# Down and output projections as three fp32r products of high and low halves

**Profiler page.** How to read it: one execution, slowest core, us unless ns; L and a number is a source line. 1 busy time by engine, 2 the same in 40 slices (tenths; PEclk the granted TensorE clock), 3 DMA queues, 4 the chain that set the end, 5 groups by cost and what they waited for, 6 DMA issues and landing times. The chain is left out here.

```text
span 5133.6 us, 181222 instructions
## 1 busy us (share of the span) xinstructions
PE 5019.6 (98%) x74904; PEld 4094.3 (80%) x74904; DVE 3367.3 (66%) x8313; ACT 2914.6 (57%) x7589; POOL 2610.9 (51%) x2308
## 2 busy tenths in 40 slices
PE   6999999999999999999999999999999999999998
PEld 5887888878888788887887878888887888878787
DVE  6557676666766567666676666766667676676765
ACT  4556555565655566555655556555565555565554
POOL 5446554455645456454464544645546455464543
PEclk9999999999999999999999999999999999999999
DMA  2211112121111211112111111201111012111110
GB/s 83 99 70 54 60 36 68 47 66 48 40 63 47 69 45 40 64 54 65 42 63 40 63 55 43 71 32 63 55 54 60 32 63 68 41 60 56 40 51 18
DMA packets 51408, 281.07 MB, mean 55 GB/s; under 512 B 5280, under 2 KB 22688, under 8 KB 33696
## 3 DMA queue, kind: packets, MB, share of 16 engines
q1 hardware_dynamic: 39840, 252.69, 13.5%
q0 software_dynamic: 10752, 16.78, 1.8%
HBM read 249.01 MB, written 28.84 MB: 54 GB/s over the span
## 5 line engine op out<-in xcount | busy, mean ns | idle before, releaser
L1501 POOL TENSOR_TENSOR q_lo<-q_mix,q_hi 128x512 fp32r<-128x512 f32 x512 | 672.0, 1313 | 1367.6 <-ACT q_hi L985 1367.5
L998 ACT ACTIVATE probs<-bank_S,neg_max 128x512 f32<-128x512 f32 x1024 | 699.3, 684 | 796.7 <-DVE neg_max L1231 640.8
L1231 DVE TENSOR_REDUCE neg_max<-bank_S 128x1 f32<-128x512 f32 x1024 | 694.9, 686 | 363.4 <-PE bank_S L715 361.1
L713 PE MATMUL bank_S<-k_hi,q_lo 128*128 128x512 f32 x2048 | 872.0, 426 | 7.5 <-POOL q_lo L1501 5.5
L715 PE MATMUL bank_S<-k_hi,q_hi 128*128 128x512 f32 x2048 | 804.4, 393 | 0.2 <-issue 0.2
L714 PE MATMUL bank_S<-k_lo,q_hi 128*128 128x512 f32 x2048 | 804.3, 393 | 0.0
L730 PEld LDWEIGHTS bank_M<-mixer_n,probs 64*64 64x64 f32 x32768 | 530.2, 135 | 171.9 <-issue 148.5
L1496 POOL TENSOR_TENSOR q_mix<-q_rope,w_pre 128x256 f32<-128x256 f32 x1024 | 634.2, 647 | 45.3 <-POOL q_lo L1501 0.9
L730 PE MATMUL bank_M<-mixer_n,probs 64*64 64x64 f32 x32768 | 597.0, 221 | 18.8 <-DVE att L1291 14.5
L1527 POOL TENSOR_TENSOR l_probs<-l_probs,l_inv 128x1024 f32<-128x1024 f32 (+1 forms) x256 | 436.9, 1707 | 223.8 <-DVE l_inv L1334 222.0
L1057 ACT ACTIVATE l_probs<-l_probs,l_least 128x256 f32<-128x256 f32 (+1 forms) x1024 | 480.0, 472 | 85.4 <-DVE l_least L1314 83.3
(11 more groups left out here) (142 smaller groups left out, 10085.7 us busy)
## 6 DMA issues: line engine op xcount, KB each, us to landing
w_qkv_hi<-split_qkv SPq DMA_DIRECT2D x30, 1536.0 KB, 6.7
w_qkv_lo<-split_qkv SPq DMA_DIRECT2D x30, 1536.0 KB, 6.3
w_hi<-split SPq DMA_DIRECT2D x30, 1408.0 KB, 6.1
w_lo<-split SPq DMA_DIRECT2D x30, 1408.0 KB, 8.5
w<-in_w SPq DMA_DIRECT2D x32, 768.0 KB, 4.2
w_o<-in_w_o SPq DMA_DIRECT2D x32, 512.0 KB, 5.1
x_in<-in_x POOLq DMA_DIRECT2D x16, 512.0 KB, 4.5
out_y<-in_x SPq DMA_DIRECT2D x16, 512.0 KB, 7.7
```

The lines of the kernel that those rows point to most:

```text
L713: mm(bank[k][:], q_lo[q], k_hi[:, s, :], start=(s == 0), stop=False)
L998: fn(probs[:, n % PB, :], bank[k][:], ACT.Exp, bias=neg_max[:, n % 2:n % 2 + 1], accum_out=row_sum[:, n % 4:n % 4 + 1]).then_inc(emptied[k ...
L1231: v.tensor_reduce(neg_max[:, n % 2:n % 2 + 1], bank[k][:], AX.X, ALU.max, negate=True)\
L1501: g.tensor_tensor(q_lo[:, c % QB], q_mix[:], q_hi[:, c % QB].bitcast(F32), ALU.subtract)\
```

**Timings so far.**

| | before |
|---|---|
| median of 3 runs | 5149.01 us (5140.02 to 5149.17) |
| profiled execution's own time | 5135.53 us |
| its span in the profile | 5133.6 us |
| TensorE matmul busy | 5019.6 us (98%), 74904 matmuls |
| VectorE busy | 3367.3 us (66%) |
| ScalarE busy | 2914.6 us (57%) |
| GpSimd busy | 2610.9 us (51%) |
| granted TensorE clock, mean | 0.997 |
| moved by DMA | 281.07 MB, mean 55 GB/s |

**Reference program.**

```python
def _layer(x, wqkv, qs, ksc, wo, lg, lb, w1, b1, w2, b2):   # the gate; twice per sequence
    q, k, v = split(shift_token(x) @ wqkv)                   # 8 heads of 64
    o = local_attention(rotary(l2norm(q) * qs), rotary(l2norm(k) * ksc), v)
    x = x + o @ wo                                           # output projection, 512 -> 256
    h = layernorm(shift_token(x)) * lg + lb
    a, g = split(h @ w1 + b1)                                # up, 256 -> 2 x 682
    x = x + (a * gelu(g)) @ w2 + b2                          # down projection, 682 -> 256
    return x

xn = layernorm(x)
s = talking_heads_attention(xn)                              # 16 heads, mixed before and after the softmax
x = x + s * silu(gate(xn))
```

**Change tried.** The gated hidden values and the local attention's output are split into a high half (rounded to fp32r) and a low half (the rest). `out_proj` and `down` call `split_mm`, which the other projections use already. A new step `hide` does the split of the hidden values on ScalarE and GpSimd. `w_o` and `w_2` are split on the chip in the first sequence, stored to DRAM and streamed back as halves; they share one region, `w_1_hi` shares the region of `w_qkv_lo`, and several activations move into regions that others used. All three orders are written anew.

```diff
@@ join_steps
         steps += [("join", l, t) for t in range(TW)] + [("weigh", l, u) for u in range(TW * QUADS)]
+        steps += [("hide", l, i) for i in range(HC)]
@@ ORDER, FIRST_ORDER, LAST_ORDER (all three new; one stretch of ORDER)
-h_turn.0 scores.27 scores.28 expand.15 part.15 mixers.13 up.0.0 expand.16 up.0.1 mix.13 up.0.2 up.0.3 up.0.4
-up.0.5 scores.29 part.16 expand.17 part.17 scores.30 mixers.14 down.0.0 down.0.1 down.0.2 down.0.3
+up.0.0 mixers.14
+up.0.1 hide.0.0 hide.0.1 up.0.2 part.16 up.0.3 hide.0.2 hide.0.3 up.0.4 up.0.5 hide.0.5 hide.0.4 scores.30 expand.17
+mix.14 scores.31 scores.32 mixers.15 down.0.0 down.0.1 down.0.2 down.0.3
...
@@ tiles
-        w_o = sb("w_o", [INNER // P, D])
-        w_1_hi = sb("w_1_hi", [KC, UP], F32R)
-        w_2 = sb("w_2", [HC, D])
+        raw_qkv_at, raw_qkv = area("raw_qkv", [KC, 3 * INNER])
+        w_qkv_lo, w_1_hi = over("w_qkv_lo", raw_qkv_at, [KC, 3 * INNER]), over("w_1_hi", raw_qkv_at, [KC, UP])
+        out_w_at, out_w = area("out_w", [2, HC, D])
+        w_o_hi, w_2_hi = over("w_o_hi", out_w_at, [INNER // P, D]), over("w_2_hi", out_w_at, [HC, D])
...
-        hidden = att[:, 0:HC, :]
+        hidden_hi = over("hidden_hi", att_at, [HC, N])
...
-        w_qkv_lo = over("w_qkv_lo", l_probs_at, [KC, 3 * INNER])
+        hidden_lo = over("hidden_lo", l_probs_at, [HC, N])
-        o_locT = sb("o_locT", [4, P])
+        o_locT_hi, o_locT_lo = (over(name, shared_at + 4 * j * INNER, [4, P]) for name, j in (("o_locT_hi", 6), ("o_locT_lo", 7)))
-        midT = sb("midT", [N + 1])
+        midT = over("midT", shared_at + 4 * 4 * INNER, [N + 1], F32)
@@ sync: weight streams (from the second sequence on)
             def qkv(step, l, t):
+                sp.wait_ge(filled["F2"], now.fill(step, "F2"))
+                if not now.first:
+                    sp.dma_start(w_1_hi[:].bitcast(F32), split_1[l, 0]).then_inc(w_1_loaded, 16)
...
             def out_proj(step, l, t):          # after the last one of a layer
-                    sp.dma_start(w_o[:], a["w_o"][(l + 1) % LAYERS]).then_inc(w_o_loaded, 16)
+                        sp.dma_start(w_2_hi[:].bitcast(F32), split_2[l, 0]).then_inc(w_2_loaded, 16)
+                        sp.dma_start(w_2_lo[:].bitcast(F32), split_2[l, 1]).then_inc(w_2_loaded, 16)
             def up(step, l, i):                # after the last one of a layer
-                    sp.dma_start(w_1_hi[:].bitcast(F32), split_1[(l + 1) % LAYERS, 0]).then_inc(w_1_loaded, 16)
+                        sp.dma_start(w_qkv_lo[:].bitcast(F32), split_qkv[(l + 1) % LAYERS, 1]).then_inc(qkv_lo_loaded, 16)
             def down(step, l, t):              # after the last one of a layer
-                    sp.dma_start(w_2[:], a["w_2"][(l + 1) % LAYERS]).then_inc(w_2_loaded, 16)
+                        sp.dma_start(w_o_hi[:].bitcast(F32), split_o[(l + 1) % LAYERS, 0]).then_inc(w_o_loaded, 16)
+                        sp.dma_start(w_o_lo[:].bitcast(F32), split_o[(l + 1) % LAYERS, 1]).then_inc(w_o_loaded, 16)
@@ tensor
                 for c in range(4):
-                    last = mm(bank["F3"][:, 0:D], o_locT[:, c, :], w_o[:, c, :], start=(c == 0), stop=(c == 3))
+                    last = split_mm(bank["F3"][:, 0:D], (o_locT_hi[:, c, :], o_locT_lo[:, c, :]), (w_o_hi[:, c, :], w_o_lo[:, c, :]),
+                                    c == 0, c == 3)
             def down(step, l, t):
-                pe.wait_ge(emptied[banks_of(("up", l, HC - 1))[0]], now.fill(("up", l, HC - 1), banks_of(("up", l, HC - 1))[0]))
+                pe.wait_ge(hidden_lo_done, now.at(hidden_lo_done, HC * (l + 1)))
...
-                    last = mm(bank[k][:, 0:D], hidden[:, i, t * P:(t + 1) * P], w_2[:, i, :],
-                              start=(i == 0), stop=(i == HC - 1))
+                    last = split_mm(bank[k][:, 0:D], (hidden_hi[:, i, rows], hidden_lo[:, i, rows]), (w_2_hi[:, i, :], w_2_lo[:, i, :]),
+                                    i == 0, i == HC - 1)
@@ scalar
+            def local_values(step, l, u):
...
+                fn(o_locT_hi[:, 2 * quad:2 * quad + 2, :], bank[LOCAL][:, 0:2 * P].rearrange("p (c i) -> p c i", c=2), ACT.Copy)\
+                    .then_inc(o_hi_done, 1)
             def half_turn(step, l):
+                fn(midT[:, 0:1], eps[:, 0:1], ACT.Copy, scale=0.0)
             def up(step, l, i):
                 if i >= 2:
-                    act.wait_ge(emptied[banks_of(("up", l, i - 2))[0]], now.fill(("up", l, i - 2), banks_of(("up", l, i - 2))[0]))
+                    act.wait_ge(hidden_lo_done, now.at(hidden_lo_done, HC * l + i - 1))
+            def hide(step, l, i):
+                k = banks_of(("up", l, i))[0]
+                act.wait_ge(emptied[k], now.fill(("up", l, i), k))
+                fn(hidden_hi[:, i, :], gelu[:, i % 2, :], ACT.Copy).then_inc(hidden_hi_done, 1)
@@ vector
             def local_values(step, l, u):
-                v.tensor_copy(o_locT[:, 2 * quad:2 * quad + 2, :],
-                              bank[LOCAL][:, 0:2 * P].rearrange("p (c i) -> p c i", c=2)).then_inc(emptied[LOCAL], 1)
+                dve.wait_ge(o_hi_done, now.at(o_hi_done, TW * QUADS * l + u + 1))
+                pairs = slice(2 * quad, 2 * quad + 2)
+                v.tensor_tensor(o_locT_lo[:, pairs, :], bank[LOCAL][:, 0:2 * P].rearrange("p (c i) -> p c i", c=2),
+                                o_locT_hi[:, pairs, :].bitcast(F32), ALU.subtract).then_inc(emptied[LOCAL], 1)
             def up(step, l, i):
-                v.scalar_tensor_tensor(hidden[0:m, i, :], bank[ka][0:m, :], b_1[l][0:m, b:b + 1], gelu[0:m, i % 2, :],
+                v.scalar_tensor_tensor(gelu[0:m, i % 2, :], bank[ka][0:m, :], b_1[l][0:m, b:b + 1], gelu[0:m, i % 2, :],
@@ gpsimd
+            def hide(step, l, i):
+                pool.wait_ge(hidden_hi_done, now.at(hidden_hi_done, HC * l + i + 1))
+                g.tensor_tensor(hidden_lo[:, i, :], gelu[:, i % 2, :], hidden_hi[:, i, :].bitcast(F32), ALU.subtract)\
+                    .then_inc(hidden_lo_done, 1)
```

More of the change, by code:

```diff
@@ L125 @@
 ORDER = """
[L126 to L140, removed]
@@ L156 @@
-project.3 talk_k talk_q down.1.0 down.1.1 talk_v down.1.2 down.1.3
+expand.0 part.0 expand.1 qkv.0.0 join.0.0 part.1 scores.0 scores.1 qkv.0.1 scores.2 expand.2 bound q_turn.0.0 mixers.0
+join.0.1 part.2 k_turn.0.0 expand.3 qkv.0.2 q_turn.0.1 k_turn.0.1 scores.3 scores.4 part.3 mix.0 join.0.2 mixers.1
+expand.4 qkv.0.3 part.4 q_turn.0.2 mix.1 scores.5 join.0.3 mixers.2 k_turn.0.2 scores.6 scores.7 expand.5 mix.2
+sigmoid.0 part.5 expand.6 q_turn.0.3 k_turn.0.3 mixers.3 scores.8 part.6 local_scores.0.0 scores.9 mix.3
@@ new lines @@
+local_scores.0.1 weigh.0.0 scores.10 expand.7 mixers.4 values.0 sigmoid.1 part.7 local_scores.0.2 scores.11 p_turn.0.0
+weigh.0.1 mix.4 weigh.0.2 mixers.5 scores.12 sigmoid.2 expand.8 local_values.0.0 part.8 p_turn.0.1 expand.9 scores.13
+silu mix.5 sigmoid.3 gated p_turn.0.2 local_values.0.1 mixers.6 part.9 local_scores.0.3 scores.14 scores.15
+out_proj.0.0 mix.6 store expand.10 mixers.7 local_scores.0.4 weigh.0.3 scores.16 scores.17 part.10 mix.7 expand.11
+local_scores.0.5 scores.18 weigh.0.4 weigh.0.5 p_turn.0.3 local_values.0.2 mixers.8 values.1 local_scores.0.6
@@ new lines @@
+up.0.1 hide.0.0 hide.0.1 up.0.2 part.16 up.0.3 hide.0.2 hide.0.3 up.0.4 up.0.5 hide.0.5 hide.0.4 scores.30 expand.17
+mix.14 scores.31 scores.32 mixers.15 down.0.0 down.0.1 down.0.2 down.0.3 part.17 expand.18 part.18 mix.15 x_turn.1
+expand.19 scores.33 qkv.1.0 join.1.0 part.19 qkv.1.1 join.1.1 values.3 q_turn.1.0 k_turn.1.0 qkv.1.2 mixers.16
+q_turn.1.1 k_turn.1.1 scores.34 join.1.2 scores.35 expand.20 mix.16 part.20 qkv.1.3 k_turn.1.2 q_turn.1.2 mixers.17
+scores.36 join.1.3 scores.37 mix.17 q_turn.1.3 scores.38 k_turn.1.3 expand.21 part.21 mixers.18 project.1
@@ L157 @@
+scores.59 mix.28 mixers.29 h_turn.1 scores.60 scores.61 mix.29 mixers.30 up.1.0 up.1.1 hide.1.0 scores.62 norm
+hide.1.1 scores.63 mix.30 mixers.31 up.1.2 up.1.3 mix.31 scale hide.1.2 hide.1.3 up.1.4 values.7 x_turn.0 up.1.5
+project.3 hide.1.5 hide.1.4 talk_k talk_q down.1.0 down.1.1 down.1.2 talk_v down.1.3
 """
 FIRST_ORDER = """
-expand.0 part.0 expand.1 qkv.0.0 part.1 join.0.0 scores.0 expand.2 scores.1 qkv.0.1 part.2 q_turn.0.0 join.0.1
-expand.3 k_turn.0.0 qkv.0.2 part.3 scores.2 join.0.2 q_turn.0.1 mixers.0 k_turn.0.1 qkv.0.3 q_turn.0.2 scores.3 mix.0
@@ L172 @@
[L172 to L176, removed]
@@ L187 @@
-project.2 shift_turn.1 mix.27 scores.57 scores.58 expand.31 mixers.28 h_scale.1 part.31 values.6 scores.59 mix.28
-mixers.29 scores.60 scores.61 mix.29 mixers.30 norm h_turn.1 sigmoid.1 mix.30 scores.62 scores.63 mixers.31 scale
-sigmoid.2 up.1.0 up.1.1 mix.31 gated sigmoid.3 up.1.2 values.7 x_turn.0 silu project.3 up.1.3 bound up.1.4 up.1.5
-talk_k talk_q down.1.0 down.1.1 down.1.2 down.1.3 talk_v
+silu expand.0 part.0 expand.1 part.1 qkv.0.0 join.0.0 scores.0 scores.1 expand.2 qkv.0.1 q_turn.0.0 mixers.0
@@ new lines @@
```

(138 more changed lines are left out.)

179 lines of the change are left out of this document (97 added, 82 removed).

**Outcome.** New time over old: 0.9981, so close to no change.

| | before | after |
|---|---|---|
| median | 5141.89 us (19 runs, 5134.93 to 5150.8) | 5133.07 us (19 runs, 5126.37 to 5139.82) |
| ratio to before | | 0.9981, 95% interval 0.9974 to 0.9987 |
| span of the profiled execution | 5133.6 us | 5126.0 us |
| TensorE matmul busy, matmuls | 5019.6 us, 74904 | 4968.1 us, 76184 |
| ScalarE / GpSimd busy | 2914.6 / 2610.9 us | 3111.0 / 2884.7 us |

A forecast was written before the change was run, and what follows sets the result against it. The prediction took TensorE as the bound, with matmuls filling 98% of the span. Its sum was 5149 - 106 saved + 10 latency = 5053 us; it predicted 5052 us, range 5018 to 5092 us.

The forecast's parts named there:

- The first term: Down and output projections on TensorE: three fp32r matmuls replace two fp32 ones per product, saving 100 to 113 us.
- The weight streams: Doubled weight streams for the two projections: they have tens of microseconds to land.
- The added work on ScalarE and GpSimd: 192 high-half copies on ScalarE (115 us) and 192 subtractions on GpSimd (250 us), both engines off the bound.
- its rival: Halves late from ScalarE and GpSimd: TensorE waits 160 us at down and output projections, ending at 5205 us; slower 0.05.
- The step that failed: Latency before down (some 2 us) and output projections (some 0.5 us), mostly covered by the new order: 10 us in all.
- the latency of the split: Down projections on TensorE: each starts some 2 us later after the last gated block.

The follow-up runs named there:

- the run with four moves: Changed kernel with part.1, scores.32, scores.34 and scores.8 moved in ORDER alone (sequences 1 to 14): 5205.28 us against 5145.88 for the kernel before, ratio 1.0127.

**Why the prediction was wrong.**

The first term had the right mechanism. The prediction took the cost of a matmul from the distance between neighbours, not from its printed duration, and forecast 100 to 113 us off TensorE for 1280 products. The distances came out as read, 0.354 us a product instead of 0.432, which is 99.8 us. When each matmul is charged with the time from the end of the one before it to its own end, the down and output projections fell by 104.8 us, from 575.2 to 470.4. That this sum lies in the range is partly luck: 17.7 us of it are waits of the old output projections that the new order alone takes away, and in one and the same order the new arithmetic saves 86.9 us there. The weight streams landed in 3.7 to 9.7 us (medians), and no long wait of TensorE after the change names one. The added work on ScalarE and GpSimd (196 and 274 us more busy) came out as estimated. (The prediction's terms add up to 5053 us, and those of its rival to 5203, which changes nothing.)

The step that failed is the next one: "the new order puts scores or the next batch's projections in between, so I charge 10 us in all". That term measured some 97 us: the profiled span fell by 7.6 us, not by 104.8. The prediction read only one stretch of the new order, around the down projection, and looked for new waits only where the arithmetic had changed. The down projections of the middle sequences are indeed covered there. The waits came elsewhere.

The main cause of the small gain is the rewritten order of the steps. Put alone on the old arithmetic it made the kernel 0.99% slower (interval 0.84 to 1.14%), 51 us, which is half of what the projections save. Counted by step, TensorE lost 76 us outside the projections by it and gained the 17.7 us at the output projections: 50.5 lost at the scores, 29.0 at the transposes of k, 3.5 gained at all other steps together. It puts GpSimd's join of q and k, 3.9 + 1.0 us, ahead of the split of the queries that TensorE wants next, and asks for the transposes of k before the join that feeds them is done. TensorE loses 1.4 us before scores step 2 and 1.3 us before the second transpose of k in the second layer, in every middle sequence. Three edits of the order alone, each of which lets one or two steps change places, gave 0.42%, 22 us, back. One of the three made a new wait of 1.3 us in exchange for 0.6; the other two alone were not run.

The rest came with the new arithmetic: 19 us outside the projections, of which 17 are the split's own latency. ScalarE has to make two high-half copies (1.15 us) before its table load and the next exponential, and scores step 32, one of the steps that were to cover the latency, waits 1.2 us for that in each middle sequence. With this step put between the first and the second down projection, the wait came back as 1.6 us at the first. The prediction had put the latency of the split at some 2 us; from the last gated block to its low half the rows show 3.8 us (2418.46 to 2422.25). These parts, 76 and 19 us, make up the loss but for 2 us before the first matmul and after the last. They come from one profiled execution of each kernel, and executions of a kernel lie up to 18 us apart.

Of the order's cost 19 us fall in the first sequence, where the weights are split (358.6 us instead of 339.7, and 351.5 in the changed kernel). There TensorE also stands at single places for which the profile names no releaser: 2.8 us in the middle of the changed kernel's first down projection. Their cause stays open.

The new order is not an accident that could be undone. With the old one, and each step of the split put behind the next up projection, the new arithmetic took 5365 us, 4.4% more than before. In one of the two layers the downs came 3.9 us before their inputs, which made 5.7 of the 15.8 us that a sequence took more than in the changed kernel; most of the rest is at the output projections, the values and the mixes. TensorE's granted clock fell to 1.2 GHz behind such gaps, for 157 us of the middle sequences. The rival of the prediction, that ScalarE and GpSimd would be late with the new halves, is what that kernel shows, at a higher price than the 5205 us named, with 3.9 us where it put 2. In the changed kernel the load on GpSimd was not the matter: with the subtraction cut from 512 columns to 16, 200 us less of work on GpSimd, it gained a tenth of a per cent, within the noise.

Two readings of the profile would have helped. TensorE at 98% busy looked like a kernel with 114 us of slack in all; but a wait shows as idle only when the last matmul has left the pipeline: the one before scores step 2 costs 1.43 us and shows as 1.16. Busy time fell by only 51.5 us and idle time rose by 43.9, while the end-to-end count gives 104.8 us saved and nearly all of it lost again. The Trainium skill states in "Perfetto Trace Analysis", section "Identifying the Most-Contended Engine", that matmul busy time is not a good measure of how close a kernel is to the roofline. The traces here agree: it is 98% before and 97% after. And the orders should have been compared around every step that feeds TensorE from GpSimd, first where the long `inv_norms` operations are.

**What to carry to other kernels.**

When a change comes with a new issue order, price the order by itself: for each step of the bound engine, look at what now stands ahead of its producer in the producer's own queue. A saving on the bound engine is kept only where its inputs are early by more than the work that was cut. Here six fixed places with 0.4 to 1.4 us each, 5.4 us in a sequence of 316, ate three quarters of the 7.1 us that the two projections saved. Moving one step moves all that stands behind it in four queues: in the run with four moves, a scores step put behind the down projections cost 6.1 us a sequence at the next qkv projection. So move one, look, and move the next.

**What the runs showed of the hardware.**

- An fp32 product of 128x128 by 128x256 takes 0.432 us of TensorE (two matmuls, 0.216 apart), three fp32r ones 0.354 us (0.118 apart). With 512 columns fp32r matmuls are 0.227 to 0.231 us apart. The Trainium skill, "TensorE: Matmul & The Clock Gate", section "Wait — 56ns, not 53.3ns?", has the columns divided by 2.4 GHz plus about 2.5 ns for back-to-back matmuls, which would be an estimate of 0.109 and 0.216 us; the fp32r matmuls here are 5 to 8% above it, and the measurement decides.
- GpSimd's `inv_norms`, a 128x16 operation, takes 2.9 to 3.9 us, two to three times as long as its subtraction of 128x512 (1.3 us). With its 3.9 us in front of the short split that TensorE needs, scores step 2 lost 1.4 us.
- Behind a gap of 3.9 us (new arithmetic in the old order) or 4.3 us (four steps moved at once) TensorE's granted clock was 0.50, 1.2 GHz. Behind the latter, matmuls of 512 columns stood 0.43 us apart instead of 0.23. Behind the gap of 2.8 us in the first sequence of the changed kernel it was 0.50 too, from 0.7 us behind the gap on and for 3.4 us. Behind gaps of 0.9 to 1.2 us in the changed kernel it stayed at 2.4 GHz: the middle sequences have no stretch at the low clock.
